# Gate sums broadcast in four parts instead of two, and the second tile's distance rows made and stored ahead of the larger parts

### What is the reference?

```
g = -softplus(x @ Wg.T + bg);  G = cumsum(g, axis=1)          # gate sums, per head and position
lam = softplus(x @ Wdl.T + Lparam)                            # weight per head, position and level
lvl[t, s] = 0 if t == s else floor(log2(t - s)) + 1           # level of a distance
A[t, s] = (q_t . k_s) * exp(G_t - G_s) * lam[t, lvl[t, s]]    # for s <= t
out = LayerNorm(A @ v @ Wo.T + x)
```

### Which lines change?

`GB_CHUNKS` gets four parts (1, 1, 2 and 4 tiles of keys, 512, 512, 1024 and 2048 KB) instead of two (1 and 7 tiles, 512 and 3584 KB), in both batches. In the first batch the distance rows of tile 1 are expanded on VectorE between the two weight quantisations of a later layer instead of within tile 0, and SyncE issues their store right after the load of tile 0's rows; then come the second part of the sums, the load of tile 1's rows, and the third and fourth parts. The other tiles keep their order.

```diff
-        GB_CHUNKS = [(0, 1), (1, NI)]
+        GB_CHUNKS = [(0, 1), (1, 2), (2, 4), (4, NI)]
...
             sums_everywhere(0, 0)
             load_distances(0)
-            for chunk in range(1, len(GB_CHUNKS)):
+            store_distances(1)
+            sums_everywhere(0, 1)
+            load_distances(1)
+            for chunk in range(2, len(GB_CHUNKS)):
                 sums_everywhere(0, chunk)
-            for T in range(1, NT):
+            for T in range(2, NT):
                 store_distances(T)
                 load_distances(T)
...
                         for k in range(2):
                             quantise(0, "w", k)
+                            if k == 0:
+                                distance_row(1)
...
-                        if it == 0 and T + 1 < NT:
+                        if it == 0 and 0 < T < NT - 1:
                             distance_row(T + 1)
```

### Where does the old version spend its time?

The page is one execution under the profiler, slowest core; times in us unless marked ns, Lnnn a source line. Parts: engine busy times, 40 slices in busy tenths (PEclk is TensorE's granted clock), DMA queues, the critical chain, the costliest instruction groups (busy, mean ns, idle before and its releaser), DMA issues. The chain is left out here.

```text
span 1254.3 us, 19876 instructions
## 1 busy us (share of the span) xinstructions
PE 1033.0 (82%) x6123; PEld 602.0 (48%) x6123; DVE 954.2 (76%) x2438; ACT 649.7 (52%) x1083; POOL 511.4 (41%) x745
## 2 busy tenths in 40 slices
PE   6868989997888994765699999999998656877767
PEld 4456777745667773553222222232222335664545
DVE  5449997738999764978799999999999399671650
ACT  3535455423544542232368898878888513523332
POOL 1226544205654421556444654533557146103330
PEclk9979999998999998886579999999999879888879
DMA  6654222334422201000000001000111000000001
GB/s 172 165 172 129 74 68 67 80 122 135 134 68 68 68 0 64 1 0 1 1 1 18 18 1 35 18 34 18 45 56 36 24 1 1 1 1 1 1 1 34
DMA packets 53367, 60.53 MB, mean 48 GB/s; under 512 B 2042, under 2 KB 48034, under 8 KB 53284
## 3 DMA queue, kind: packets, MB, share of 16 engines
q1 hardware_dynamic: 53284, 59.51, 15.6%
HBM read 40.56 MB, written 18.94 MB: 47 GB/s over the span
## 5 line engine op out<-in xcount | busy, mean ns | idle before, releaser
L1917 DVE TENSOR_REDUCE BIG<-PS 128x1 f32<-128x512 f32 x512 | 319.3, 683 | 28.1 <-PE PS L987 26.6
L1423 ACT ACTIVATE MID<-PS 128x1024 f32<-128x1024 f32 x193 | 192.0, 1025 | 37.3 <-PE PS L997 35.6
L2144 POOL TENSOR_TENSOR MID<-MID 128x256 f32<-128x256 f32 (+1 forms) x128 | 101.5, 796 | 243.0 <-ACT MID L1308 219.3
L987 PE MATMUL PS<-MID 64*128 64x512 bf16 x512 | 165.4, 404 | 7.7 <-DVE BIG L1917 3.3
L771 PE MATMUL PS<-BIG,XNT 128*128 (+4 forms) x384 | 152.9, 510 | 2.5 <-DVE BIG L1781 1.4
L800 PEld LDWEIGHTS PS<-BIG,MID 128*128 128x128 f32 x1152 | 142.9, 197 | 14.6 <-issue 8.1
L800 PE MATMUL PS<-BIG,MID 128*128 (+1 forms) x1152 | 145.8, 282 | 0.2 <-ACT MID L1322 0.2
L1305 ACT ACTIVATE MID<-BIG,GT 128x128 f32 (+13 forms) x112 | 81.1, 724 | 122.8 <-DVE MID L1712 122.2
L997 PE MATMUL PS<-MID 64*128 64x512 bf16 x512 | 126.1, 388 | 2.8 <-ACT MID L1423 2.1
L790 PE MATMUL PS<-CST,MID 128*128 128x128 f32 x576 | 90.1, 285 | 44.9 <-DVE MID L1744 43.8
L1322 ACT COPY MID<-PS 128x512 f32<-128x512 f32 (+3 forms) x192 | 84.5, 474 | 71.7 <-PE PS L790 71.2
(11 more groups left out here) (303 smaller groups left out, 1898.1 us busy)
## 6 DMA issues: line engine op xcount, KB each, us to landing
skew<-MID SPq DMA_DIRECT2D x16, 1024.0 KB, 4.7
MID<-skew SPq DMA_DIRECT2D x16, 1024.0 KB, 5.4
BIG<-sums SPq DMA_DIRECT2D x2, 3584.0 KB, 27.4
MT<-in_L_ffn_up_weights SPq DMA_DIRECT2D x5, 512.0 KB, 3.8
NW<-in_L_ffn_down_weights SPq DMA_DIRECT2D x5, 512.0 KB, 3.6
NW<-in_L_ffn_up_weights SPq DMA_DIRECT2D x4, 512.0 KB, 3.7
MT<-in_L_ffn_down_weights SPq DMA_DIRECT2D x4, 512.0 KB, 3.6
skew<-CST SPq DMA_DIRECT2D x2, 512.0 KB, 4.5
```

The source lines that it names most:

```text
L987: mm(d_bank(D_AT[e]), Q1T[u % 2][rows, h // 2, P * i:P * i + P], KT[u % 2][rows, h // 2, BANK * c:BANK * c + BANK], start=True, stop=True) ...
L1423: nc.scalar.activation(PSLOT[n % NP], slot, ACT.Exp).then_inc(a_left, 1)
L1917: nc.vector.reduce_max(MX[:, u % 2, i, h, c:c + 1], d_bank(n), AX.X).then_inc(d_left, 1)
L2144: ptt(E[:, k, c:c + w], E[:, k, c:c + w], WN[:, T % 2, bass.ds(h, 1), 256 - w:256].rearrange("p o s -> p (o s)"), ALU.mult).then_inc(ew_re ...
```

### What were the times without the change?

| | |
|---|---|
| time, median of 3 runs | 1252.75 us (1252.25 to 1254.04) |
| the profiled execution: time, span | 1256.23 us, 1254.3 us |
| PE / DVE / ACT / POOL busy, share of the span | 82% / 76% / 52% / 41% |
| store of distance rows, 1024 KB, 16 times | median 4.7 us from issue to landing |
| load of distance rows, 1024 KB, 16 times | median 5.4 us |
| first broadcast of the sums (512 KB), issued at 39.06 us | landed 15.1 us later |
| first tile's decay starts, last one's clamp | 55.1 us, 458.2 us |

### What did the forecast say?

One DMA queue and its order, not an engine, was taken to set the time. 1252.75 + 11 (first half) + 3 (second half), trimmed a little for quicker larger parts, gave 1265 us, range 1248 to 1270.

### What happened to the run time?

Slower: a run takes 0.78% more time than it did.

The kernel took 1263.02 us (median of four runs, 1261.1 to 1264.48) against 1253.12 us before: a ratio of 1.0078, 95% interval 1.0061 to 1.0095. It became 9.9 us slower. The span of the profiled execution went from 1254.3 to 1262.6 us, which is 8.3 us; the four runs of the new kernel lie 3.4 us apart.

A forecast was written before the change was run, and what follows sets the result against it.

The forecast's parts named there:

- That a part costs nearly the same at any size: Gate-sum broadcasts: about 12 us per part of any size, so four parts occupy the queue about 48 us instead of 26.
- The reason given: Gate-sum broadcasts: each part has the same 1,024 rows and re-reads the same few places, hence about 12 us each.
- Tile 1 some 4 us sooner: First half: part 1 runs until about 70, load 1 until 73, so tile 1 starts about 4 us sooner.
- Tile 2 some 11 us later: First half: parts 2 and 3 hold the queue until about 97; tile 2 starts at 105 instead of 93.16.
- Another 3 us in the second batch: Second half: parts end near 290, the store of 285.80 waits; tile 9 starts near 299 instead of 296.26.
- The forecast loss of 14 us: Whole kernel: 11 us lost at tile 2 in the first half plus 3 us at tile 9 in the second.
- the 2 us taken off it as a margin: Whole kernel: the sum trimmed a little, to 1265 us, for larger parts being somewhat quicker.
- Expanding tile 1's rows early is free: First half, VectorE: expanding row 1 early falls into an idle stretch and costs nothing.
- The other side: Rival: 1 MB and 2 MB parts at the 3584 KB byte rate, tile 2 near 89.5, 1249 us; faster given 0.25.

### Why was the prediction right on the loss and off in its smaller terms?

**The main cause.** The change splits one long broadcast of the gate sums into three shorter ones. The eight heads' rows lie 8 KB apart in DRAM, and at that distance a short part is slow: 512 KB took about 15 us from issue to landing, at some 40 GB/s. In the second batch, where they are issued one right after the other, four parts hold the one DMA queue for 38.9 us where two held it for 26.6. In the first batch the distance rows of tile 2 (the third tile of 128 queries; a tile cannot go on before its rows are stored in DRAM and loaded back) go through the same queue; their store, issued at 80.25 us, took 16.4 us to land instead of 6.1, and tile 2 started at 102.71 us instead of 93.16. These 9.55 us are, but for the scatter of single executions, the 9.9 us that the kernel lost. With the four parts alone, in the old order, the kernel took 1270.31 us, against 1253.82; with the new order alone it took 1253.9. With the heads 9 KB apart and all else as in the change, except that the sums are stored head by head, the kernel took 1240.39 us and tile 2 started at 80.82; with the sums stored head by head but 8 KB apart it took 1266.82.

**That a part costs nearly the same at any size** (some 12 us) was read from two landing times, 13.8 us for 512 KB and 26.1 us for the 3584 KB queued behind it. It held in direction and was too strong in size: four such parts would be 48 us, and they took 38.9. In the second batch the first part landed 15.2 us after its issue, and the others 9.5, 6.9 and 7.3 us after the part ahead of them, with 512, 1024 and 2048 KB. Only the first part moves at 40 GB/s throughout; after it 84 GB/s are seen with rows of 512 bytes still, and up to 214 with the longer ones. Why the short rows go faster then is not shown. The reason given, that the same few places are read again and again, is only half of it: at 9 KB the same rows are read just as often, and 512 KB land after 4.0 us, at 286 GB/s in the stretch of the short parts.

**Tile 1 some 4 us sooner.** It came 0.8 us sooner (76.41 instead of 77.20). The step that failed is the end of the second part: put at 70 us, it was waited for until 73.05, with tile 1's load behind it. Some 2 us of this could be read beforehand: the first part was put to end at about 52 us, but in the kernel before it landed at 54.2 (issued at 39.06, 15.1 us to landing). The second part then took 13.5 us behind tile 1's store (landed by 59.56), not 12. The early store bought next to nothing, because the transfer ahead of the load still took its full time.

**Tile 2 some 11 us later** was right in mechanism and near in size: 9.55 us. The last part landed at 94.3 us where the prediction had the parts end at 97, and store and load took another 8.4 us, against 8. That the end came so near is in part luck: the first two parts ended 3 us later than was put, and the two larger ones then took 18 us after tile 1's load, not 24. The Trainium skill, "DMA: Bandwidth & Descriptors", section "Two DMAs through the same engine are not ordered", says that within one queue of one engine descriptors start in order; the trace is in line with it, as the store of 80.25 landed at 96.6, behind the last part at 94.3.

**Another 3 us in the second batch** did not come: tile 9, the second of that batch, started 9.61 us later than before, no more than tile 2. The four parts, put at 48 us, were done at 289.6 us, 6 us before tile 9's store was issued at 295.55. The forecast loss of 14 us, 11 and 3, was therefore 4 us too large, and the 2 us taken off it as a margin, for larger parts being somewhat quicker, made up for half of that.

**Expanding tile 1's rows early is free.** It was:

```profile
39.48 4.70 DVE L1700 COPY MID<-SP 128x8 f32<-128x8 f32 x9
...
54.99 0.48 DVE L1715 TENSOR_SCALAR MID<-BIG,GT 128x128 f32<-128x128 f32 x2 [7.87 <-ACT BIG L1336]
```

The nine copies took 4.70 us instead of 1.77, while GpSimd was busy beside them, but VectorE idled 7.9 us afterwards anyway, and the first tile's decay started at 54.99 us, against 55.08 before.

**The other side** was 1249 us if the two larger parts (1024 and 2048 KB) moved at the byte rate of the 3584 KB part. It put them at about 8 us together; at the 12.3 us that it read for 3584 KB they would be 10.5. Behind the part ahead of them they took 14.2 us in the second batch. Whether short parts are that slow is decided by the layout in DRAM: with 9 KB between the heads the kernel with the change took 1240.39 us.

### What carries over to other kernels?

Before a broadcast or a strided load is split to get its first part sooner, compare the landing times of a short and a long one in the trace: if, as here, seven times the bytes take about the same time, a split can make the whole longer (38.9 us instead of 26.6), and what is issued later on the same queue pays for it. Where a transfer moves at 40 GB/s with nothing else in its way, look at the layout of its source first; here two unused rows of padding per head (1 KB, with the sums stored head by head) were worth about 23 us to the changed kernel (1240.39 against 1263.02) and 5.6 us to the one before (1248.11 against 1253.71).

### What did the runs show of the hardware?

- Eight rows of 512 bytes, each read for 128 partitions, as the first part of a batch, moved at some 40 GB/s when they lay 8 KB apart and landed after about 15 us; at 9 KB they landed after 4.0 us, and 1,024 rows at places of their own after 4.2 us.
- The long part gained as well, though less: 3584 KB, issued 0.4 to 0.5 us behind a 512 KB part, landed 9.3 us after it at 9 KB (12.9 us from its issue, the part ahead 4.0), and 12.8 us after it at 8 KB (26.1 and 13.8).
- The DMA engines' busy share does not tell such a transfer from a good one by itself: with the heads 8 KB apart it stood at 0.82 in a stretch that moved 40 GB/s, and at 0.74 in one that moved 209.
- The nine copies that expand a tile's rows took 4.70 us on VectorE in a stretch in most of which GpSimd was busy, and 1.77 us in the kernel before. That GpSimd is the reason was not tried.
